# Both attentions in TensorE tiles of 32 output partitions, and a near bias in three bf16 parts

## The edit

Every TensorE product of the two attentions that had 128 output partitions (the products for the maximum, the scores, the near bias, layer 0's output projection), 64 (layer 1's output projection) or, in layer 0's transpose of the maxima, 64, becomes several products of 32 output partitions each, with the same moving data and the same contracted rows. The near bias is held as three bf16 parts, stacked on 96 contracted rows, and is added by one round of four products with three stacked 32 x 32 identities, where it was two float32r products. The setup stage makes the parts with four VectorE operations and lays them out with twelve small DMAs. The two cost constants change, and with them the interleaving. The cut leaves out declarations of the temporaries and of two semaphores.

```diff
--- before.py
+++ after.py
@@ -41,7 +40,8 @@
 LATEST = (0.75, 0.85)
 
 
-V_EXTRA, BAND_EXTRA = 480, 300
+CG = 32
+V_EXTRA, BAND_EXTRA = 60, 260
 UNITS = 4
 S_SLOTS, PROB_SLOTS = 3, 16
 FOLD_AT, INVERT_AT, STORE_AT, SPREAD_AT = (2, 2), (4, 5), (5, 6), (6, 7)
...
@@ -126,7 +126,7 @@
     t.h = sb("h", [P, TILES, D])
     t.ident = sb("ident", [P, P])
     t.ident_bf = sb("ident_bf", [P, P], BF16)
-    t.ident_r = sb("ident_r", [P, P], F32R)
+    t.eyes = sb("eye_by_part", [3 * CG, CG], BF16)
     t.ones_bf = sb("ones_bf", [P, P], BF16)
     t.before = sb("before", [P, P], BF16)
     t.wqT = [sb(f"wqT{l}", [P, DT, D]) for l in range(2)]
...
@@ -140,7 +140,7 @@
     t.stats = sb("row_stats", [P, TILES, 6])
     t.mean, t.inv = sb("mean", [P, TILES]), sb("inv", [P, TILES])
     t.bias_strip = sb("bias_strip", [P, STRIP])
-    t.band = [sb(f"band{i}", [P, BAND], F32R) for i in range(2)]
+    t.near = sb("bias_near", [3 * CG, P // CG, BAND], BF16)
     LS = STRIP + P - 1
     strip_dram = nc.dram_tensor("strip_rows", [P, LS], F32).ap()
     row_dram = nc.dram_tensor("strip_row", [1, LS], F32).ap()
...
@@ -230,10 +232,16 @@
                             row, slot = (j, gg) if l == 0 else (gg, j)
                             sp.dma_start(t.woP[l][32 * row:32 * row + HD, slot, :],
                                          woT[d0 % P:d0 % P + HD, l, d0 // P, :]).then_inc(placed, 16)
+                sp.wait_ge(near_ready, 1)
+                for s in range(3):
+                    for c in range(P // CG):
+                        sp.dma_start(t.near[CG * s:CG * (s + 1), c, :], near_part[CG * c:CG * (c + 1), s, :]
+                                     ).then_inc(near_in, 16)
                 sp.wait_ge(parts_ready, 3)
                 for s in range(3):
                     sp.dma_start(t.far_dram[s * KT:(s + 1) * KT, :], fp[s][:]).then_inc(parts_out, 16)
                 sp.wait_ge(parts_out, 48)
+                sp.wait_ge(near_in, 16 * 3 * (P // CG))
                 sp.wait_ge(placed, 16 * 2 * HEADS)
                 sp.wait_ge(small_in, 64)
 
...
@@ -317,7 +325,9 @@
                 dve.tensor_copy(ids[:], psB[:, 0:TILES]).then_inc(ids_ready, 1)
                 dve.wait_ge(ident_in, 16)
                 dve.tensor_copy(t.ident_bf[:], t.ident[:])
-                dve.tensor_copy(t.ident_r[:], t.ident[:])
+                for s in range(3):
+                    mine = slice(CG * s, CG * (s + 1))
+                    dve.tensor_copy(t.eyes[mine, :], t.ident[mine, mine])
 
                 dve.wait_ge(sig, 1)
                 chain(dve.tensor_scalar(g[:, 2:3], g[:, 2:3], 1.0, None, ALU.add))
...
@@ -340,8 +350,11 @@
                 for b in batches:
                     if b == 2:
                         dve.wait_ge(band_ready, 1)
-                        chain(dve.tensor_copy(t.band[0][:], psB[:, 0:BAND]))
-                        chain(dve.tensor_tensor(t.band[1][:], psB[:, 0:BAND], t.band[0][:].bitcast(F32), ALU.subtract))
+                        chain(dve.tensor_copy(near_part[:, 0, :], psB[:, 0:BAND]))
+                        chain(dve.tensor_tensor(near_rest[:], psB[:, 0:BAND], near_part[:, 0, :], ALU.subtract))
+                        chain(dve.tensor_copy(near_part[:, 1, :], near_rest[:]))
+                        dve.tensor_tensor(near_part[:, 2, :], near_rest[:], near_part[:, 1, :], ALU.subtract
+                                          ).then_inc(near_ready, 1)
                         dve.wait_ge(col_in, 32)
                         dve.wait_ge(masks_in, 32)
                         chain(dve.tensor_scalar(far[:], above[:], vcol[:, 0:1], None, ALU.mult))
...
@@ -751,13 +764,17 @@
             for h in range(heads):
                 for k0 in range(0, w, 512):
                     k1 = min(w, k0 + 512)
-                    mm = pe.matmul(cols[:, h, k0:k1], qst[g % G][0:PROD, j + h, qt * P:(qt + 1) * P],
-                                   kst[g % G][0:PROD, j + h, k0:k1], start=True, stop=True)
+                    for c in range(0, P, CG):
+                        q = qt * P + c
+                        mm = pe.matmul(cols[c:c + CG, h, k0:k1], qst[g % G][0:PROD, j + h, q:q + CG],
+                                       kst[g % G][0:PROD, j + h, k0:k1], start=True, stop=True)
             return mm
 
         def pe_turn(pe, g, r, bank):
-            return pe.transpose(bank[0:2 * NM, 0:P // 2].bitcast(BF16),
-                                negm[:, g % 2, r].rearrange("p s n -> p (s n)"), t.ident_bf[:])
+            rows = negm[:, g % 2, r].rearrange("p s n -> p (s n)")
+            for c in range(0, 2 * NM, CG):
+                mm = pe.transpose(bank[c:c + CG, 0:P // 2].bitcast(BF16), rows[:, c:c + CG], t.ident_bf[:])
+            return mm
 
         def dve_max(dve, chain, g, i, bank, n, aux_free, negm_ready):
             qt, j, heads = jobs[i]
...
@@ -806,15 +823,19 @@
                 for k in range(2):
                     q = (2 * i + k) * P
                     for g in range(2):
-                        mm = pe.matmul(bank[:, k * D:(k + 1) * D], on[:, g, q:q + P], t.woP[layer][:, 2 * (hg % 2) + g, :],
-                                       start=(g == 0), stop=(g == 1))
+                        for c in range(0, P, CG):
+                            mm = pe.matmul(bank[c:c + CG, k * D:(k + 1) * D], on[:, g, q + c:q + c + CG],
+                                           t.woP[layer][:, 2 * (hg % 2) + g, :], start=(g == 0), stop=(g == 1),
+                                           skip_group_check=True)
                 return mm
             for r in range(4):
                 for k in range(2):
                     j = 2 * (i % 2) + k
                     lhs = on[:, i // 2, j * 256:(j + 1) * 256].rearrange("p (u r) -> p r u", r=4)[:, r]
-                    mm = pe.matmul(bank[64 * k:64 * k + 64, 0:D], lhs, t.woP[layer][:, r, :],
-                                   start=(r == 0), stop=(r == 3))
+                    for c in range(0, 64, CG):
+                        at = 64 * k + c
+                        mm = pe.matmul(bank[at:at + CG, 0:D], lhs[:, c:c + CG], t.woP[layer][:, r, :],
+                                       start=(r == 0), stop=(r == 3))
             return mm
 
         def dve_out(dve, hg, i, bank, n, aux_free, stats_ready):
...
@@ -983,14 +1004,16 @@
                 if r < TURNS and kt == 0 and u == 0:
                     pe.wait_ge(m_in[r][g % G], MAX_IN * times(g))
                 bank = psS[:, n % S_SLOTS, 512 - (q1 - q0):512]
-                mm = pe.matmul(bank, kst[g % G][0:KS, j, kt * P:(kt + 1) * P], qst[g % G][0:KS, j, q0:q1],
-                               start=True, stop=True)
+                for c in range(0, P, CG):
+                    mm = pe.matmul(bank[c:c + CG], kst[g % G][0:KS, j, kt * P + c:kt * P + c + CG],
+                                   qst[g % G][0:KS, j, q0:q1], start=True, stop=True)
                 if not causal:
                     o = kt * P - 64
                     c0, c1 = max(q0, o), min(q1, o + BAND)
                     if c0 < c1:
-                        for i in range(2):
-                            mm = pe.matmul(bank[:, c0 - q0:c1 - q0], t.ident_r[:], t.band[i][:, c0 - o:c1 - o],
+                        for c in range(0, P, CG):
+                            mm = pe.matmul(bank[c:c + CG, c0 - q0:c1 - q0], t.eyes[:],
+                                           t.near[:, c // CG, c0 - o:c1 - o],
                                            start=False, stop=True, skip_group_check=True)
                 mm.then_inc(scores_full, 1)
```

More of the change, by code:

```diff
@@ L16 @@
 F32 = mybir.dt.float32
-F32R = mybir.dt.float32r
 BF16 = mybir.dt.bfloat16
@@ L167, in start @@
         fp = [tb_(f"far_part{i}", [KT, S], BF16) for i in range(3)]
+        near_rest = tb_("near_rest", [P, BAND])
+        near_part = tb_("near_part", [P, 3, BAND], BF16)
         n = moment_buffers(tb_)
@@ L177, in start @@
                    "ids_ready", "made", "zeroed", "key_out", "turned", "moved", "placed", "sig", "chain", "row_ready",
-                   "row_out", "sheared", "strip_in", "col_in", "band_ready", "parts_ready", "parts_out",
+                   "row_out", "sheared", "strip_in", "col_in", "band_ready", "near_ready", "near_in", "parts_ready", "parts_out",
                    "lora_turned", "lora_moved", "delta_ready", "added", "stats_ready", "var_ready", "root_ready") as (
@@ L182, in start @@
             (ids_f_ready, ids_turned, ids_ready, made, zeroed, key_out, turned, moved, placed, sig, chain_sem,
-             row_ready, row_out, sheared, strip_in, col_in, band_ready, parts_ready, parts_out,
+             row_ready, row_out, sheared, strip_in, col_in, band_ready, near_ready, near_in, parts_ready, parts_out,
              lora_turned, lora_moved, delta_ready, added, stats_ready, var_ready, root_ready) = more[2 * B:]
```

## The computation

```python
# layer 0: 16 heads of 16, rotary q and k, causal
scores = einsum('bhqd,bhkd->bhqk', q, k) * scale
scores = where(causal, scores, -inf)
attn = softmax(scores, axis=-1)
out = einsum('bhqk,bhkd->bhqd', attn, v)
return einsum('bsd,ed->bse', out, Wo)
...
# layer 1: 16 heads of 16, not causal, a bias by distance
idx = clip(pos + TB_LEN // 2, 0, TB_LEN - 1)      # pos = k - q, TB_LEN = 125
scores = einsum('bhqd,bhkd->bhqk', Q, K) / sqrt(hd)
scores = scores + sigmoid(et_gate) * time_bias[:, :, idx] + is_gate
attn = softmax(scores, axis=-1)
context = attn @ V                                # then a reshape that mixes heads
return context @ Wo.T + bo
```

## The kernel as it stood

| what | before |
|---|---|
| median of 3 runs | 2993.7 us (2987.4 to 2994.9) |
| the profiled execution | 2987.8 us, span 2986.1 us |
| granted TensorE clock, mean of the span | 0.887 of full speed |
| TensorE matmul busy, share of the span | 2433.7 us, 82% |
| VectorE / ScalarE / GpSimd busy | 54% / 43% / 22% |
| attention of layer 0 (205 to 850 us): TensorE / VectorE / ScalarE busy | 525.6 / 456.5 / 338.6 us of 645, clock 0.92 |
| attention of layer 1 (1722 to 2620 us): TensorE / VectorE / ScalarE busy | 870.4 / 647.8 / 522.5 us of 898, clock 0.98 |

### Profiler output for the unedited kernel

The page is one execution under the profiler, slowest core; times in us unless marked ns, Lnnn a source line. Parts: engine busy times, 40 slices in busy tenths (PEclk is TensorE's granted clock), DMA queues, the critical chain, the costliest instruction groups (busy, mean ns, idle before and its releaser), DMA issues. The chain is left out here.

```text
span 2986.1 us, 48554 instructions
## 1 busy us (share of the span) xinstructions
PE 2433.7 (82%) x16539; PEld 1531.8 (51%) x16539; DVE 1616.2 (54%) x3762; ACT 1286.6 (43%) x2743; POOL 643.2 (22%) x1060
## 2 busy tenths in 40 slices
PE   4673888988876199999983869999999999993475
PEld 2341233333335199999972525555555555552453
DVE  4686777776725111111106658677776776732833
ACT  0241655555542033333321625565665655661032
POOL 7451333333323511111110000000000000001443
PEclk6785999999985599999996969999999999996587
DMA  4256544433202423333313762232223223105365
GB/s 116 71 163 130 77 70 66 71 66 66 45 13 58 153 72 103 110 96 102 129 39 131 244 112 34 41 61 42 41 44 62 37 41 53 32 13 127 83 176 192
DMA packets 216508, 252.12 MB, mean 84 GB/s; under 512 B 38844, under 2 KB 166796, under 8 KB 216133
## 3 DMA queue, kind: packets, MB, share of 16 engines
q1 hardware_dynamic: 172614, 168.61, 26.1%
q0 software_dynamic: 19776, 44.22, 4.8%
q10 hardware_dynamic: 23872, 36.19, 3.8%
HBM read 276.06 MB, written 87.74 MB: 122 GB/s over the span
## 5 line engine op out<-in xcount | busy, mean ns | idle before, releaser
L1071 ACT ACTIVATE attn_prob<-attn_ps_scores_and_out 128x512 f32<-128x512 f32 (+3 forms) x1792 | 886.6, 554 | 678.0 <-PE attn_ps_scores_and_out L986 371.0
L771 DVE CUSTOM_DVE_ANT_0 attn_junk<-attn_ps_aux,all_bias_strip 128x1024 bf16<-128x1024 f32 x512 | 612.3, 1223 | 210.4 <-PE attn_ps_aux L754 207.5
L754 PE MATMUL attn_ps_aux<-attn_k_rows,attn_q_rows 96*128 96x512 bf16 (+3 forms) x1792 | 508.6, 372 | 108.4 <-DMA attn_k_rows<-qk_parts 71.1
L986 PE MATMUL attn_ps_scores_and_out<-attn_q_rows,attn_k_rows 122*128 122x512 bf16 (+4 forms) x1792 | 573.9, 363 | 17.9 <-ACT attn_prob L1071 12.8
L771 DVE CUSTOM_DVE_ANT_0 attn_junk<-attn_ps_aux,attn_mask 128x896 bf16<-128x896 f32 (+7 forms) x512 | 362.8, 753 | 111.3 <-PE attn_ps_aux L754 109.4
L993 PE MATMUL attn_ps_scores_and_out<-all_band,all_ident_r 128*128 128x192 f32 (+2 forms) x1280 | 338.8, 360 | 0.0
L754 PEld LDWEIGHTS attn_ps_aux<-attn_k_rows,attn_q_rows 96*128 96x128 bf16 x1792 | 131.4, 99 | 395.2 <-DVE attn_mx L771 202.7
L1606 ACT ACTIVATE experts_hidden<-experts_ps_hidden,kept_b 128x128 f32<-128x128 f32 x568 | 162.7, 368 | 346.9 <-PE experts_ps_hidden L1559 346.9
L993 PEld LDWEIGHTS attn_ps_scores_and_out<-all_band,all_ident_r 128*128 128x128 f32 x1280 | 243.7, 193 | 68.5 <-issue 0.8
L986 PEld LDWEIGHTS attn_ps_scores_and_out<-attn_q_rows,attn_k_rows 122*128 122x128 bf16 (+1 forms) x1792 | 166.5, 98 | 214.9 <-ACT attn_prob L1071 89.5
L1022 PE MATMUL attn_ps_scores_and_out<-attn_prob,attn_v 128*32 128x256 f32 x4096 | 274.1, 385 | 0.7 <-ACT attn_prob L1071 0.7
(11 more groups left out here) (234 smaller groups left out, 2424.8 us busy)
## 6 DMA issues: line engine op xcount, KB each, us to landing
experts_w<-L_ffn_W ACTq DMA_DIRECT2D x142, 1024.0 KB
qk_parts<-proj_part SPq DMA_DIRECT2D x192, 128.0 KB, 2.3
attn_q_rows<-qk_parts SPq DMA_DIRECT2D x192, 128.0 KB, 4.3
attn_k_rows<-qk_parts SPq DMA_DIRECT2D x192, 128.0 KB, 6.8
v_rows<-proj_v_stage SPq DMA_DIRECT2D x16, 1024.0 KB, 4.8
attn_v<-v_rows SPq DMA_DIRECT2D x32, 512.0 KB, 8.3
combine_y_rows<-y_rows SPq DMA_DIRECT2D x24, 512.0 KB, 7.7
experts_x_tile<-x_rows SPq DMA_DIRECT2D x71, 128.5 KB, 2.1
```

The costliest lines, as they stand in the source:

```text
L754: mm = pe.matmul(cols[:, h, k0:k1], qst[g % G][0:PROD, j + h, qt * P:(qt + 1) * P], kst[g % G][0:PROD, j + h, k0:k1], start=True, stop=True)
L771: ins = dve.tensor_tensor_reduce(junk[:, n % 4, h * w:(h + 1) * w], cols[:, h, 0:w], added, 1.0, NEG, ALU.add, ALU.max, mx[:, g % 2, c + h ...
L986: mm = pe.matmul(bank, kst[g % G][0:KS, j, kt * P:(kt + 1) * P], qst[g % G][0:KS, j, q0:q1], start=True, stop=True)
L1071: act.activation(prob[:, n % PROB_SLOTS, at:512], psS[:, n % S_SLOTS, at:512], ACT.Exp).then_inc(probs_ready, 1)
```

## A guess before measuring

TensorE was taken to pace layer 1's attention, and layer 0's with waits for VectorE. Counting 100 us in layer 1, 12 in layer 0, less a few for setup DMAs: 2994 - 110 = 2884, predicted 2885 us, range 2830 to 2950.

## Measured

New time over old: 0.961, so faster.

The changed kernel takes 2876.1 us (median of four runs, 2865.7 to 2889.3) against 2994.3 us before (four runs too, where the table before has three): ratio 0.961, 95% interval 0.956 to 0.965, 118 us less. The profiled execution is the longest of the four, 2889.3 us with a span of 2887.5 us, so its trace accounts for 99 of the 118 us.

A forecast was written before the change was run, and what follows sets the result against it.

The forecast's parts named there:

- two causes: TensorE in both attentions: array shape changes around products with v, and two float32r near bias products; layer 1 gains 119 us.
- The main cause: Layer 1's attention, paced by TensorE (busy 870 of 898 us): 119 us to gain, of which 100 counted.
- The price of a change of shape: Around each product with v: 0.10 us in, 0.14 out; 61 us in layer 1, 46 in layer 0.
- The near bias was undervalued: Layer 1's near bias: 0.20 us on average before, at most 0.11 after; 0.09 saved on 640 units, 58 us.
- four cost at most 0.11 us: New near bias round: eight 32-column products take 0.22 us, so four cost at most 0.11.
- The loss at narrow products: Layer 0's 256 products of 128 columns become bound by issue, 0.06 us more each: 15 us lost.
- Layer 0 gave almost nothing: Layer 0's attention: 31 us to gain, of which a third to a half shows, 12 us.
- The way to slower: Four bf16 products not overlapping fully: 0.28 us instead of 0.22 on some 3000, 180 us more, near 3065; slower 0.10.

## Review

### Why the prediction was right, and where its terms were off

The forecast of 2885 us, faster, held: 2876 us. Its two causes are the right ones. That the sum came within 9 us of the time is in part luck, because several terms were off in ways that cancelled.

- **The main cause** is that layer 1's attention, which TensorE paces (busy 953 of 979 us), lost TensorE work: it is 104 us shorter (979.4 to 875.6 us), where 100 of 119 us were counted. The near bias is the larger part. With it left out of both kernels, the total falls by 111 us before and by 38.5 us after, so the new form is worth 72 us; the change of shape, with the placing of the jobs, is the other 44 us (2881.7 against 2837.6).
- **The price of a change of shape** was read rightly, 0.10 us into and 0.14 us out of a product with v. With all products in 32-wide tiles both are gone (0.22 us before a product with v, and 0.86 instead of 1.01 for it). With the other products in tiles of 64 beside the 32 of v they are back, 0.11 and 0.15 us. The Trainium skill states the rule on its page TensorEngine Tiling (Array Packing), Key Properties: a change of tiling mode drains TensorE. The trace agrees that a change costs, and gives the price, 0.24 to 0.26 us for a change there and back. The forecast counted 61 us for layer 1's 256 products with v and left out its output projection, whose 64-wide products changed the shape too (1.94 to 1.72 us for each 16 of them, by estimate some 10 us in all with the way in). With the bias out of both kernels TensorE's busy time in layer 1 falls by 47 us and the attention by 37; where the rest of the counted time went is not shown.
- **The near bias was undervalued**, at 58 us: 0.20 us on average before, which the trace bears out (0.24, 0.21 and 0.15 at 256, 192 and 64 columns), less 0.11 after. The step at fault is "four cost at most 0.11 us", a bound used as the value. At 256 columns it is 0.11, but four products of 64 columns take 0.03 us, and the average is 0.08. 67 us of the bias showed in layer 1.
- **The loss at narrow products did not occur.** The forecast took 15 us off layer 0, because four products of 128 columns would be bound by issue and cost 0.06 us more. No run shows that term: sixteen take 0.23 us, 0.06 for each four, and the four whole ones in their place took 0.24 before. The Trainium skill's page TensorEngine Tiling (Array Packing), Instruction Overhead, states some 60 cycles for a matmul however short; at the full clock that would be 0.025 us each and 0.10 for four by an estimate from it. Side by side, the four of 64 columns took 0.03 us, so the measurement decides against it for such products.
- **Layer 0 gave almost nothing**, where 12 us were forecast: 627.3 to 625.9 us, and 627.6 to 622.9 in the pair without layer 1's near bias, with its products as much cheaper as in layer 1 (0.36 to 0.22 us for a product with v of 128 columns). VectorE, which takes its jobs in a fixed order, waited 18 us less for maximum products and 19 us more for the transfer of the sums that its reciprocal needs, so its own line is as long as before. Whether that wait alone holds layer 0 stays open: issuing the transfer 2.1 us earlier did not shorten the wait (58.8 us both times), since the transfer then took longer (5.6 us instead of 3.7). TensorE's granted clock was also at its lower level for 44 us of the stretch read there (310 to 850 us) instead of 24, and the placing of the jobs alone moves layer 0 by 13 us (next point), as much as the forecast gain.
- **The interleaving was not priced at all.** With the two cost constants of before, the changed kernel takes 2906 us, so 30 of the 118 us need them; 13 us of it show in layer 0's attention, which with the old constants is slower than before the change (639 against 627 us).
- **The way to slower**, that four bf16 products side by side might not overlap, did not come: two products take 0.44 us whole or in four parts each.

What the new kernel leaves in layer 1 is partly a new wait: 18 us in which TensorE stands still, up to 3 us at a time, that the kernel before does not have. The trace ties it to the loading of TensorE's instructions: twice the records need twice the loads (113 packets of 16 KB against 57), and each of the ten waits follows a load that came late while the DMA engines were full with q, k and v rows, and ends 1.3 to 1.9 us after that load landed. No run moved the loads alone, so what the kernel would gain without these waits is not shown.

### What to carry to other kernels

When a TensorE-bound stretch alternates between tile shapes, read the price from start to start: the product ahead of the change, and the odd-shaped product with and without a product of the same shape behind it. If that is a few tenths of a us some hundred times, put all products of the stretch into the smallest tile shape; side by side they cost the same here (0.22 us for 512 columns either way). Then look for TensorE waits with no visible cause, since a product cut into four is four instructions to load instead of one. Re-fit the interleaving afterwards, and count the gain only where TensorE is the engine that never waits.

### What the runs showed of the hardware that was not expected

- Products in 32-wide tiles side by side took time by their columns alone down to 64 columns: four of them 0.22 us at 512 columns, 0.11 at 256, 0.06 at 128, 0.03 at 64.
- TensorE can run out of instructions. It stood still for up to 3 us in mid-product, 18 us in ten waits with 113 packets of instruction loads in 753 us, 6 us with 95 in 715, none with 63 in 745. Each wait in the 753 us followed a load that was late while data transfers filled the DMA engines (share 1.04 to 1.10), and five times the granted clock fell to 1.2 GHz at the end of such a wait or just behind it, for 17 us in all.
- A transfer of 16 KB issued 2.1 us earlier landed hardly earlier for its reader: 5.6 us from issue to landing instead of 3.7. Where the DMA engines were nearly idle (share 0.14) the same transfer took 2.4 us, and 8.1 where their share was 0.81.
